# A second product with 512 moving columns, joined from four PSUM banks, in a two-layer feed-forward kernel

### What is the reference?

```
norm = layernorm(x) * (1 + scale) + shift           # masked
fwd  = gelu(norm @ ssm_w1 + b1) @ ssm_w2 + b2       # bwd: the same with its own weights
x    = x + gate_msa * where(mask, fwd + bwd, 0)
n2   = layernorm(x) * (1 + scale_mlp) + shift_mlp
h    = gelu_tanh(n2 @ ff_w1 + ff_b1)                # 256 -> 512
out  = x + gate_mlp * (h @ ff_w2 + ff_b2)           # 512 -> 256
```

### What does the change do?

One wide matmul for high and low second weights.

The high and low second weights lie side by side, and one matmul of 512 columns makes both products of the high hidden part. High and low columns of a tile land in two halves of a bank; tiles 2 and 3 use two banks of `ps_h`. ScalarE copies the low-weight half of a pair of tiles, VectorE adds it to the other half (`join`), and GpSimd multiplies by the gate and adds the bias. The residual comes one step later, `gated` has two buffers, and negating the mean and adding epsilon go from VectorE to GpSimd. Steps 3 to 14 use this form; steps 1 and 2 and the last two products keep the old one. The feed-forward weights are split in step 3 instead of steps 6 and 7.

```diff
-        w2_hi = [sb(f"w2_hi{f}", [P, HC, D], F32R) for f in range(2)]
-        w2_lo = [sb(f"w2_lo{f}", [P, HC, D], F32R) for f in range(2)]
+        w2s = [sb(f"w2_split{f}", [P, HC, 2, D], F32R) for f in range(2)]
...
+        wide_psum = (ps_o[:, 0:2, :], ps_o[:, 2:4, :],
+                     ps_h[:, 2, :].rearrange("p (m d) -> p m d", d=D), ps_h[:, 3, :].rearrange("p (m d) -> p m d", d=D))
...
-            def reciprocal_std(b, q):
+            def reciprocal_std(b, q, own=True):
+                if own:
+                    pool.wait_ge(s_aggr, b + 1)
+                    nc.gpsimd.tensor_tensor(vare[q][:], mv[q][:, :, 1], eps4[:], ALU.add).then_inc(s_var, 1)
+                    nc.gpsimd.tensor_tensor(negm[q][:], mv[q][:, :, 0], minus4[:], ALU.mult).then_inc(s_negm, 1)
...
+            def times_gate(b, q, f):
+                upd = gated[q][:].rearrange("p (t d) -> p t d", d=D)
+                pool.wait_ge(s_gated, NT * b + NT)
+                nc.gpsimd.tensor_tensor(upd, upd, gate[f].unsqueeze(1).broadcast_to([P, NT, D]),
+                                        ALU.mult).then_inc(s_mult, 1)
+            def add_gated_bias(b, q, f):
+                upd = gated[q][:].rearrange("p (t d) -> p t d", d=D)
+                pool.wait_ge(s_mult, b - (WIDE0 - 1))
+                nc.gpsimd.tensor_tensor(upd, upd, gateb[f][:].unsqueeze(1).broadcast_to([P, NT, D]),
+                                        ALU.add).then_inc(s_upd, 2)
...
+            def low_part(b, j):
+                act.wait_ge(s_o, NT * b + (2 * j + 2))
+                nc.scalar.activation(side[j][:], pair_psum[j][:, :, 1, :], ACT.Copy).then_inc(s_side, 1)
...
                 if not tail:
                     act.wait_ge(s_scaled, i - 1)
                     normalise(i + 2, q, fnext)
+                if not last:
+                    for j in range(2):
+                        low_part(i - 1, j)
...
+            def join(b, q, j):
+                if j == 0:
+                    dve.wait_ge(s_res, b - 1)
+                dve.wait_ge(s_side, 2 * (b - WIDE0) + (j + 1))
+                nc.vector.tensor_tensor(gated[q][:, 2 * j * D:(2 * j + 2) * D].rearrange("p (t d) -> p t d", d=D),
+                                        pair_psum[j][:, :, 0, :], side[j][:], ALU.add).then_inc(s_gated, 2)
...
-                g_low(i, q, 0)
-                g_low(i, q, 1)
-                residual(i - 2, fprev[0])
-                g_low(i, q, 2)
-                g_low(i, q, 3)
-                if not last:
-                    n_low(i + 1, 1 - q)
-                gate_half(i - 1, fprev[1], 0)
+                for c in range(HC):
+                    g_low(i, q, c)
+                n_low(i + 1, 1 - q)
+                residual(i - 3, 1 - q, fres)
                 if not tail:
                     scale_rows(i + 2, fnext)
-                gate_half(i - 1, fprev[1], 1)
+                else:
+                    residual(i - 2, q, fres)
+                for j in range(2):
+                    join(i - 1, 1 - q, j)
...
+                if after_wide and c >= 2:
+                    pe.wait_ge(s_gated, NT * (i - 2) + (c + 1))
...
+            def wide_product(b, q, f):
+                pe.wait_ge(s_ghi, HC * b + HC)
+                pe.wait_ge(s_gated, NT * b)
+                for t in range(NT):
+                    if t >= 2:
+                        pe.wait_ge(s_glo, HC * (b + 1) + (t + 1))
+                    for c in range(HC):
+                        nc.tensor.matmul(wide_psum[t], g_hi[q][:, c, t * P:(t + 1) * P], w2s[f][:, c, :, :],
+                                         start=(c == 0), stop=False)
+                pe.wait_ge(s_glo, HC * b + HC)
+                for t in range(NT):
+                    for c in range(HC):
+                        ins = nc.tensor.matmul(wide_psum[t][:, 0, :], g_lo[q][:, c, t * P:(t + 1) * P],
+                                               w2_hi[f][:, c, :], start=False, stop=(c == HC - 1))
                     ins.then_inc(s_o, 1)
```

More of the change, by code:

```diff
@@ L37 @@
 EPS = 1e-6
+WIDE0 = 2
 HEAD = 2
@@ L67, in build @@
         g_lo = [sb(f"g_lo{q}", [P, HC, BT], F32R) for q in range(2)]
-        gated = sb("gated", [P, BW])
+        gated = [sb(f"gated{q}", [P, BW]) for q in range(2)]
+        side = [sb(f"side{j}", [P, 2, D]) for j in range(2)]
         w1 = [sb(f"w1_{f}", [P, 2, KD, D]) for f in range(2)]
@@ L72, in build @@
         w2 = [sb(f"w2_{f}", [P, HC, D]) for f in range(2)]
-        w2_hi = [sb(f"w2_hi{f}", [P, HC, D], F32R) for f in range(2)]
-        w2_lo = [sb(f"w2_lo{f}", [P, HC, D], F32R) for f in range(2)]
+        w2s = [sb(f"w2_split{f}", [P, HC, 2, D], F32R) for f in range(2)]
+        w2_hi = [w2s[f][:, :, 0, :] for f in range(2)]
+        w2_lo = [w2s[f][:, :, 1, :] for f in range(2)]
         adaw = [sb(f"adaw{f}", [P, 3, KD, D]) for f in range(2)]
@@ L101, in build @@
         mhalf = sb("mhalf", [P, NT])
+        eps4 = sb("eps4", [P, NT])
+        minus4 = sb("minus4", [P, NT])
         rstd = [sb(f"rstd{q}", [P, NT]) for q in range(2)]
@@ L142, in build @@
         s_var = sem("variance_ready")
+        s_negm = sem("negated_mean_ready")
         s_stat = sem("stats_ready")
@@ L164, in build @@
         s_gated = sem("gated_ready")
+        s_side = sem("low_part_of_tile_copied")
+        s_mult = sem("update_times_gate_ready")
         s_upd = sem("update_ready")
@@ L180, in build @@
         last_psum = (ps_o[:, 0:2, :], ps_o[:, 2:3, :], ps_n[:, 0:1, 0:D])
+        wide_psum = (ps_o[:, 0:2, :], ps_o[:, 2:4, :],
+                     ps_h[:, 2, :].rearrange("p (m d) -> p m d", d=D), ps_h[:, 3, :].rearrange("p (m d) -> p m d", d=D))
+        pair_psum = (ps_o[:].rearrange("p (t m) d -> p t m d", m=2), ps_h[:, 2:4, :].rearrange("p t (m d) -> p t m d", d=D))
         block = ctx.enter_context(nc.Block())
@@ L252, in _ @@
             nc.gpsimd.memset(mhalf[:], -0.5).then_inc(s_const, 1)
+            nc.gpsimd.memset(eps4[:], EPS).then_inc(s_const, 1)
+            nc.gpsimd.memset(minus4[:], -1.0).then_inc(s_const, 1)
             nc.gpsimd.memset(ident[:], 0.0).then_inc(s_id0, 1)
@@ L256, in _, with neg_mean_rstd, add_bias @@
                                     pattern=[[-1, P]], channel_multiplier=1).then_inc(s_id, 1)
-            def reciprocal_std(b, q):
+            def reciprocal_std(b, q, own=True):
[3 more added lines that the diff above has]
+                    nc.gpsimd.tensor_tensor(negm[q][:], mv[q][:, :, 0], minus4[:], ALU.mult).then_inc(s_negm, 1)
                 pool.wait_ge(s_var, b + 1)
                 nc.gpsimd.tensor_tensor(rstd[q][:], vare[q][:], mhalf[:], ALU.pow).then_inc(s_rstd, 1)
-            def neg_mean_rstd(b, q):
+            def neg_mean_rstd(b, q, n=-1):
+                pool.wait_ge(s_negm, b + n)
                 pool.wait_ge(s_rstd, b + 1)
                 nc.gpsimd.tensor_tensor(nmr[q][:], negm[q][:], rstd[q][:], ALU.mult).then_inc(s_nmr, 1)
-            def add_bias(b, f, j):
-                half = gated[:, 2 * j * D:(2 * j + 2) * D].rearrange("p (t d) -> p t d", d=D)
-                pool.wait_ge(s_gated, 2 * b + (j + 1))
+            def add_bias(b, q, f, j):
+                half = gated[q][:, 2 * j * D:(2 * j + 2) * D].rearrange("p (t d) -> p t d", d=D)
+                pool.wait_ge(s_gated, NT * b + (2 * j + 2))
                 nc.gpsimd.tensor_tensor(half, half, gateb[f][:].unsqueeze(1).broadcast_to([P, 2, D]),
                                         ALU.add).then_inc(s_upd, 1)
+            def times_gate(b, q, f):
[8 more added lines that the diff above has]
+                                        ALU.add).then_inc(s_upd, 2)
             def add_shift(b, f):
@@ L299, in _ @@
                                     ALU.mult).then_inc(s_silu, 1)
-            pool.wait_ge(s_const, 1)
-            reciprocal_std(0, 0)
-            neg_mean_rstd(0, 0)
+            pool.wait_ge(s_const, 3)
+            reciprocal_std(0, 0, own=False)
+            neg_mean_rstd(0, 0, n=1)
             split_lo(w1_lo[0], w1[0], w1_hi[0], 0, s_whi, 1)
             split_lo(w1_lo[0], w1[0], w1_hi[0], 1, s_whi, 2)
-            reciprocal_std(1, 1)
+            reciprocal_std(1, 1, own=False)
             add_shift_tail(1)
@@ L308, in _, with step @@
             split_lo(w2_lo[0], w2[0], w2_hi[0], 1, s_whi, 4)
[L311 to L317, removed]
+            def step(i, q, fprev, fnext, plain=False, tail=False, split=False):
+                if plain:
+                    add_bias(i - 2, q, fprev, 1)
+                else:
+                    times_gate(i - 2, q, fprev)
                 if not tail:
@@ L320, in step @@
                     neg_mean_rstd(i + 2, q)
-                add_bias(i - 1, fprev[1], 0)
+                if not plain:
+                    add_gated_bias(i - 2, q, fprev)
+                if split:
+                    for h in range(2):
+                        split_lo(w1_lo[1], w1[1], w1_hi[1], h, s_wsplit_hi, 1 + h)
+                    for h in range(2):
```

(169 more changed lines are left out.)

### Where does the old version spend its time?

One profiled execution on the slowest core, in us unless ns is written; L12 is line 12 of the kernel. 1 busy time (PEld: TensorE's weight loads), 2 busy tenths in 40 slices (PEclk: granted clock), 3 DMA queues, 4 the chain that ended last, 5 costly groups with the idle time before them and its releaser, 6 DMA issues.

```text
span 210.0 us, 3688 instructions
## 1 busy us (share of the span) xinstructions
PE 205.5 (98%) x1319; PEld 184.8 (88%) x1319; DVE 175.6 (84%) x368; ACT 134.8 (64%) x235; POOL 124.3 (59%) x96
## 2 busy tenths in 40 slices
PE   7999999999999999999999999999999999999993
PEld 3778898999989898998989899898989989898993
DVE  6798999899898898899999797969878796453645
ACT  4469897929386594949778392947749294835400
POOL 2545696567582917949493937749294865527040
PEclk9999999999999999999999999999999999999999
DMA  6997840000000000000000000020202001020205
GB/s 199 345 403 272 259 165 0 5 0 0 3 0 0 2 0 2 0 0 0 3 0 0 0 5 0 0 103 2 100 0 100 0 35 65 0 100 0 100 3 200
DMA packets 5345, 12.96 MB, mean 62 GB/s; under 512 B 722, under 2 KB 1106, under 8 KB 5332
## 3 DMA queue, kind: packets, MB, share of 16 engines
q1 hardware_dynamic: 5186, 12.72, 16.7%
q10 hardware_dynamic: 146, 0.07, 0.1%
HBM read 8.60 MB, written 4.19 MB: 61 GB/s over the span
## 4 chain that ended last, share of the span: by engine, by line
PE 96%; DVE 2%; issue 0%; DVEq 0%
PE ps_o L793 43%; PE ps_h L775 42%; PE ps_n L758 7%; PE ps_h L744 2%; PE ps_o L738 1%; PE ps_h L732 1%; PE ps_n L793 1%; DVE xhat L576 0%; PE ps_h L738 0%; DVE norm L586 0%; DVE norm L641 0%; DVE norm L637 0%; DVE gated L719 0%; DVE X L725 0%; DVE warm L614 0%
## 5 line engine op out<-in xcount | busy, mean ns | idle before, releaser
L270 POOL TENSOR_TENSOR gated<-gated,gateb 128x512 f32<-128x512 f32 x30 | 49.0, 1633 | 60.0 <-DVE gated L554 59.9
L440 ACT ACTIVATE ps_h<-ps_h,cond 128x512 f32<-128x512 f32 x64 | 42.3, 661 | 51.5 <-PE ps_h L775 48.7
L793 PE MATMUL ps_o<-w_hi,g_hi 128*128 128x256 f32 x252 | 72.4, 287 | 0.0
L793 PE MATMUL ps_o<-w_hi,g_lo 128*128 128x256 f32 x252 | 71.3, 283 | 0.0
L793 PE MATMUL ps_o<-w_lo,g_hi 128*128 128x256 f32 x252 | 71.3, 283 | 0.0
L775 PE MATMUL ps_h<-n_hi,w_hi 128*128 128x512 f32 x128 | 50.2, 392 | 0.0
L775 PE MATMUL ps_h<-n_hi,w_lo 128*128 128x512 f32 x128 | 50.0, 391 | 0.0
L793 PEld LDWEIGHTS ps_o<-w_lo,g_hi 128*128 128x128 f32 x252 | 48.3, 192 | 0.1
L793 PEld LDWEIGHTS ps_o<-w_hi,g_hi 128*128 128x128 f32 x252 | 48.3, 192 | 0.1
L793 PEld LDWEIGHTS ps_o<-w_hi,g_lo 128*128 128x128 f32 x252 | 48.3, 192 | 0.0
L547 DVE TENSOR_TENSOR g_lo<-ps_h,g_hi 128x512 fp32r<-128x512 f32 x64 | 42.0, 681 | 7.1 <-ACT g_hi L443 6.8
(11 more groups left out here) (71 smaller groups left out, 196.9 us busy)
## 6 DMA issues: line engine op xcount, KB each, us to landing
X<-x SPq DMA_DIRECT2D x7, 512.0 KB, 5.7
y<-X SPq DMA_DIRECT2D x7, 512.0 KB, 2.6
w<-ssm_bwd_w SPq DMA_DIRECT2D x4, 256.0 KB, 6.9
w<-ff_w SPq DMA_DIRECT2D x4, 256.0 KB, 5.5
adaw<-ada_w SPq DMA_DIRECT2D x3, 256.0 KB, 4.6
adaw<-ffada_w SPq DMA_DIRECT2D x3, 256.0 KB, 6.3
X<-x SPq DMA_DIRECT2D x2, 256.0 KB, 3.2
b2s<-b SPq DMA_DIRECT2D x1, 384.0 KB, 7.6
```

Source lines behind the costliest of these rows:

```text
L270: nc.gpsimd.tensor_tensor(half, half, gateb[f][:].unsqueeze(1).broadcast_to([P, 2, D]), ALU.add).then_inc(s_upd, 1)
L440: nc.scalar.activation(ps_h[:, c, :], ps_h[:, c, :], func, bias=b1s[:, f * HC + c:f * HC + c + 1]).then_inc(s_gelu, 1)
L793: ins = nc.tensor.matmul(dst, g[:, c, t * P:(t + 1) * P], w[:, c, :], start=(c == 0 and n == 0), stop=(c == HC - 1 and n == 2))
```

### How fast was the old version?

| what | value |
|---|---|
| time, median of 3 runs | 212.1 us (211.88 to 212.29) |
| the profiled execution | 211.81 us, span 210.0 us |
| TensorE busy | 205.5 us (98%), granted clock 1.00 |
| VectorE busy | 175.6 us (84%); 18.87 us of 100 to 120 us |
| ScalarE busy | 134.8 us (64%) |
| GpSimd busy | 124.3 us (59%); 13.73 us of 100 to 120 us |

### What was predicted before the run?

TensorE was taken to bound the kernel, its matmuls end to end in the chain. 2.5 us saved over 12 steps, less 0.3 us allowed for waiting on joins, gave 209.8 us, range 208.9 to 211.5; faster 0.80.

### Faster or slower?

New time over old: 0.9872, so faster.

With the change the kernel takes 209.43 us (209.19 to 209.84, 4 runs) against 212.19 us (211.88 to 212.48, 4 runs) for the kernel before beside it. The ratio is 0.9872, with a 95% interval of 0.9848 to 0.9896: faster by 1.0 to 1.5%. The profiled execution took 209.19 us, its span is 207.4 us.

A forecast was written before the change was run, and what follows sets the result against it.

The forecast's parts named there:

- The size of the step: Second product of a block, TensorE: 5.76 us to 5.55 us, 0.2 us less; 2.5 us less over steps 3 to 14.
- 0.3 us set aside for waiting: First product's chunk 2 waiting for joins: some steps may wait a few tenths, 0.3 us allowed in all.
- The work of the other engines: Off the chain if in time: ScalarE two 0.6 us copies, GpSimd about 2.4 us more per step, VectorE 11.3 to about 10.
- the joins' 2.4 us: Joins end about 2.4 us after the second product; chunk 2 of the next first product needs them at 2.7 us.
- four residuals of 622 ns: VectorE's residual instructions, taken as 4 x 622 ns in the estimate of when the joins end.
- The rival: Busier GpSimd slows VectorE; joins 0.8 us later, first product waits 0.5 us in steps 3 to 10: 213.6 us; slower 0.13.
- Start and tail: The kernel's stretches before and after the changed steps: both claimed to stay as they were.

### Why was the prediction right, and where it missed?

**Main cause: 16 fewer matmuls in each of 12 steps, each with a fixed cost of 13 ns.** The forecast was 209.8 us (208.9 to 211.5); measured were 209.43 us. With nothing undone but the width, two matmuls of 256 columns for each of 512, the kernel took 211.46 us beside 211.66 us for the kernel before, ratio 0.9994 (0.9979 to 1.0009): the gain was gone. Between one matmul and the next lie 1.92 us / 16 = 120 ns for 256 columns, 1.39 us / 8 = 174 ns for 384 (measured in a run that moved only these), and 1.81 us / 8 = 226 ns for 512. The 256 columns between the first and the last of these cost 106 ns, 0.41 ns each, which is one column per cycle at the granted clock of 1.00 (2.4 GHz). So the columns alone are 107, 160 and 213 ns, and 13 to 14 ns are left each time, whatever the width. Sixteen times 13 ns are 0.21 us a step; measured are 0.19. Each matmul comes with a weight load of its own, and the runs do not tell which of the two the 13 ns belong to. The Trainium skill, "TensorE: Matmul & The Clock Gate", section "Wait — 56ns, not 53.3ns?", gives for back-to-back matmuls the same form, columns at 2.4 GHz plus a fixed cost, but with about 2.5 ns. The trace agrees with the form and not with the figure, and the measured 13 ns decide; an estimate by the page's figure would be a gain of 16 x 2.5 = 40 ns a step.

**The size of the step.** Forecast were 0.2 us less per step and 2.5 us in all. Measured are 5.75 to 5.56 us for the second product and 145.23 to 142.96 us for steps 3 to 14, 2.27 us. A little was lost since the eight wide matmuls behind the transposes take 1.84 us and not 1.81.

**How close the number came is partly luck.** The forecast's parts, 212.1 - 2.5 us and 0.3 us set aside for waiting, add up to 209.9 and not 209.8. The gain was 0.23 us smaller than forecast and the 0.3 us were not needed; the two nearly cancel. The kernel before had a median of 211.66 us in 13 later runs, and 211.66 - 2.27 = 209.39 us, beside the 209.43 measured.

**The work of the other engines stayed off the chain.** VectorE was forecast to go from 11.3 to about 10 us of work per step; over steps 3 to 10 it goes from 88.28 to 79.72 us, 11.04 to 9.97 us each. Moving the negation of the mean and the addition of epsilon to GpSimd was not needed for the gain: with both back on VectorE and nothing else changed, steps 3 to 14 took 142.96 us, as without, and the kernel 209.63 us.

**The step that missed: the joins' 2.4 us and the 0.3 us of waiting allowed for it.** Chunk 2 of the next first product overwrites tiles that must be joined first. The forecast put the end of the joins 2.4 us behind the second product, 0.3 us ahead of chunk 2 at 2.7 us, with four residuals of 622 ns in between. In the changed kernel the second join ends 2.1 us behind it in step 3 (58.26 against 56.16 us) and 1.4 us in step 8 (117.14 against 115.71 us), and no step waits. The 622 ns were a mean of two things. In the kernel before, over 100 to 125 us (shortest, median and longest, ns):

```profile
L566 DVE SCALAR_TENSOR_TENSOR X<-gated,maskf,X x11: 470/473/1512, 99.2 to 123.4; 128x256 f32<-128x256 f32 x11
```

In the changed kernel it is 471 ns at the least, 476 ns in the median, and up to 1,686 ns when GpSimd is at work as one starts. Four of them take, in its timeline in steps 3, 5 and 7:

```profile
52.87 3.06 DVE L623 SCALAR_TENSOR_TENSOR X<-gated,maskf,X 128x256 f32<-128x256 f32 x4
...
76.69 2.42 DVE L623 SCALAR_TENSOR_TENSOR X<-gated,maskf,X 128x256 f32<-128x256 f32 x4
...
100.53 1.66 DVE L623 SCALAR_TENSOR_TENSOR X<-gated,maskf,X 128x256 f32<-128x256 f32 x4
```

In step 3 GpSimd is splitting weights until 54.85 us, 2.0 us after the residual's start; in step 5 its bias addition runs until 77.63 us, 0.9 us after; in step 7 it ends at 100.50 us, just before, and the residual takes 1.66 us. So the joins come earlier from step 3 to step 5. From step 7 on it is ScalarE's copies that they wait for, and 1.4 us is little more than the last copy and the last join, 0.60 and 0.69 us. Step 8:

```profile
115.52 0.69 DVE L613 TENSOR_TENSOR gated<-ps_o,side 128x512 f32<-128x512 f32 x1 [0.29 <-ACT side L485]
116.45 0.69 DVE L613 TENSOR_TENSOR gated<-ps_h,side 128x512 f32<-128x512 f32 x1 [0.24 <-ACT side L485]
```

The mean is not the whole miss: in step 3 the four residuals take 3.06 us, more than 4 x 622 ns, and the joins still end 2.1 us behind. Which other term made 2.4 us of it stays open. The 0.3 us set aside for waiting were not spent; without them the parts add up to 209.6 us.

**The rival.** The way to 213.6 us was that VectorE, slowed by the busier GpSimd, ends the joins 0.8 us later and the first product waits for them. It did not come about, but its wait is real. With the wide matmuls cut to 384 columns chunk 2 of a first product began 0.05 us after the second join ended, steps 4 to 11 lasted 11.36 to 11.75 us where the later ones lasted 11.06 to 11.11, and the kernel took 202.23 us instead of the 199.2 expected. The four residuals ahead of those joins took 2.77 us beside GpSimd's bias addition, and not 1.66.

**Start and tail.** The forecast had them stay. The profile after begins step 3 0.39 us earlier, but with the old order of the tanh and of the loading of the GELU table put back alone the kernel took 209.28 us. The first embedding matmuls start at 5.82 and 6.35 us in two profiles of the old order and at 5.95 to 6.32 us in three of the new. From their end to step 3 it is 37.4 us in each. What moves their start is open. So of the 2.6 us between the spans 2.27 us are the change's; the interval of the ratio, 2.2 to 3.2 us of 212.2, holds that too.

### What carries over to other kernels?

Where one engine's instructions stand end to end in the chain, price a change by the distance between starts at both sizes, and multiply the fixed part by the instructions saved: two operands side by side, moved as one, save 13 ns a matmul here and cost copies and joins that other engines must have time for. Before trusting a mean duration in a sum of slack, look whether it mixes instructions that ran with those that stood still: here 622 ns were some 475 ns and, in a few, a wait. And find out what takes over next: here a circle over ScalarE and VectorE, which took 11.3 to 11.7 us when TensorE was given less to do, against a step of 11.91 us.

### What did the runs show of the hardware that was not expected?

A small instruction of VectorE lasted as long as what GpSimd was doing. With the negation back on VectorE, its timeline has 1.2 us for four elements per partition, against 0.21 us for the same on GpSimd in the changed kernel:

```profile
119.09 1.22 DVE L578 TENSOR_SCALAR negm<-mv 128x4 f32<-128x4 f32 x1
120.22 0.16 DVE L580 TENSOR_SCALAR vare<-mv 128x4 f32<-128x4 f32 x1
```

GpSimd's timeline in the same run:

```profile
117.87 2.41 POOL L297 TENSOR_TENSOR gated<-gated,gates 128x1024 f32<-128x1024 f32 x1
120.46 1.02 POOL L279 TENSOR_TENSOR rstd<-vare,mhalf 128x4 f32<-128x4 f32 x1 [0.18 <-DVE vare L580]
```

The negation ends at 120.31 us, GpSimd's multiplication at 120.28 us; the next instruction of the same kind, with that multiplication done, takes 0.16 us. The residual instructions, two inputs in SBUF, show it too: in the run with the wide matmuls cut to 384 columns they start at 110.41 us, while GpSimd's bias addition runs from 109.31 to 111.71 us, and take 2.77 us instead of 1.66. The Trainium skill, "SBUF — State Buffer", section "Who interferes with whom", says that a VectorE instruction with two inputs in SBUF contends with a GpSimd instruction that reads SBUF, and that the pair of ports that the two engines share is an exclusive lock. For the residuals the trace agrees: 2.77 - 1.66 = 1.1 us, close to the 1.3 us that the addition still had to run. For the negation, with one input, the ends that fall together are what is shown. The joins and low parts, with an input in PSUM, keep their 0.68 us beside GpSimd's work (114.84 us, with the shift running from 114.39 to 116.81 us).
